# A two-layer RWKV, expert and attention kernel: the start of layer zero reordered, its slots found later, its scatter in two groups, and its head norm done by channel half with GpSimd's power

## The chip, the cores and the metric

One Trainium2 chip, all 8 NeuronCores. Each core runs the whole program on one of the eight batch entries (512 tokens of 256 channels); the cores do not talk to each other. The metric is the device time in microseconds of the slowest core for one execution.

## The reference, cut to what matters

Two layers. Layer zero is an RWKV mixer with 16 heads plus a top-2-of-8 expert network; layer one is a global and a local attention plus another expert network. The change touches layer zero alone.

```
xn = layernorm(x)
# mixer: dx = neighbours of xn (conv) - xn
t5 = tanh((xn + dx*maa_x) @ maa_w1)                     # five groups of 32
x_f = xn + dx*(maa_f + t5[f] @ maa_w2[f])               # f in w, k, v, r, g: five mixed inputs
gate = tanh-form of sigmoid(dx @ gate_w + gate_b)
r, k, v, g = x_r@Wr, x_k@Wk, x_v@Wv, silu(x_g@Wg)
w = exp(-exp(time_decay + tanh(x_w@decay_w1)@decay_w2))
y = r * (forward and backward decayed sums of k v)      # 16 values per head
y = headnorm(y over 16) * ln_w + ln_b                   # 16 heads of 16
mixer = (y*g) @ Wo
# experts: 2 of 8 by score, hidden 704
ffn = sum over the 2 experts of score * (silu(xn@W1)*(xn@W2))@W3
x = x + mixer + ffn
```

## The kernel before

Constants: `P` = 128 partitions, `T` = 512 tokens in `TT` = 4 tiles, `D` = 256 channels in `C2` = 2 halves, `STEPS` = 30, `NG` = 16 value groups, `PIECES` = 48, `Y_FROM` = 24. Every engine has its own hand-written program (`block.sync` for SP, which issues DMAs; `gpsimd` for POOL; `vector` for DVE; `scalar` for ACT; `tensor` for PE). Each engine works strictly in order, and semaphores with counts (`wait_ge`, `then_inc`) join them. Layer zero is a start, a loop of 30 steps, and an end.

**Start.** PE transposes `xn_tok` to `xnT`, computes the routing scores and `t5`, then runs projections `unit(n)` in the order of `UNITS`: `gate` (two halves), `v`, `tw`, `k`, `decay`, `r`, `g`. A projection is done with fp16 high and low parts, three matmuls for each product. The high part is a copy on ACT (`high_mixed`), the low part a subtraction: channel half 0 on DVE, half 1 on POOL (both called `low_mixed`). A mixed input is made by `mix` (PE, ten fp32 matmuls in the order of `MIXED`) and `mixed(i)` (DVE; it holds `low_mixed(i-1)` inside). Routing: `rank_scores` (DVE), `count_chosen` (PE, into bank 7), then `find_slots` (DVE, some twenty tiny operations after `mixed(0)`), which raises `routed` to 2 when `slot_id` is there (L653) and to 3 with `weight_row`. PE's `mix` waits for `routed` 2 before it overwrites bank 7. POOL's `scatter_tokens` (after its `low_mixed(0)`) issues eight indirect DMAs (L467) of `xn_tok` rows to `scratch_xg`, which SP has filled with zeros from the tile `zeros` (L331). The buffer `r` is the same memory as `xn_tok`: ACT's `unit` for `r` waits until all eight have landed. SP stores `v` to `scratch_v`, issues 24 loads of `v_rep` (L369), then loads the tokens of the first experts (L352) once the scatters have landed.

**Loop.** 15 jobs (8 experts and 7 spare jobs for experts with over 128 tokens), two steps each. At step `s` PE does `up(s)` (L1046), `down(s//2-1, s%2)` (L1072), `turn_hidden(s-1)` (L1057) and `sum_keys(n)` (L1092) twice in three steps; ACT does `silu_of` (L838), `copy_hidT` (L845), `copy_y`, `copy_xgT`; DVE does `piece(2s)`, `product(s)` (L671), `piece(2s+1)`. A value group is three pieces: two of two scans, and one that sums both directions (L699), forms the outer product of the next group (L681) and weighs by `r` (L705). Weights sit in `NW` = 3 buffers: SP loads jobs 0 to 7, POOL's `gather_weights(j)` (L475, L479) jobs 8 to 14, each once `up` or `down` of job `j-3` is done. POOL's own loop runs over steps and also holds four subtractions for layer one's weights (`FFN1_STEPS` = 22 to 25, L510): SP loads a quarter into `stage1` (L377), ACT makes the high half (L936), POOL the low one. SP's `load_consts1` at step 25 loads `down1` (1.5 MB, L384) and the rest of layer one's constants.

**End.** `gate_y(0)` (L711) is done at step 13, `gate_y(1)` at 25. At steps 25 and 26 PE turns all of `y` to tokens, ACT copies it to the memory of `kv` (L940); DVE takes the mean off (L719 to L723), squares and sums (L728, L730), ACT takes the square root (L944, two table loads), DVE the reciprocal and the product (L734, L736); PE turns it back at steps 29 and 30 (L1112), ACT applies `ln_w`, `ln_b` (L948), DVE multiplies by `g` (L742). After the loop PE does `mixer_out` (L1120) into banks 1 and 3. SP stores each job's output (L356), and after the last store POOL gathers two rows per token (L489), DVE combines them (L766) and layer one begins.

Of the kernel before, what the change touches and what calls it, by code (L numbers as in the profile page):

```python
# [21 lines left out]
P = 128  # L22
# [98 lines left out]
def layer_zero(nc, a, v_dram, xg_dram, yg_dram, keep):  # L121
    with ExitStack() as ctx:
# [17 lines left out]
        FFN1_STEPS = [Y_FROM + n for n in (-2, -1, 0, 1)]  # L140
        assert Y_FROM + 5 < STEPS
# [34 lines left out]
        zeros = sb("zeros", [P, D])  # L176
        fit = sb("fit", [P, 6, TT * E0])
        spill = sb("spill", [P, 4, E0])
# [45 lines left out]
        scanned_kv = kv[:].rearrange("p i j t -> p (i j t)")  # L224
        more, same = (fwd[:, 1].rearrange("p j t -> p (j t)")[:, n * TT * E0 * E0:(n + 1) * TT * E0 * E0] for n in range(2))
        y_tok = scanned_kv[:, 0:TT * D].rearrange("p (n d) -> p n d", d=K)
        y_sq = scanned_kv[:, TT * D:2 * TT * D].rearrange("p (n d) -> p n d", d=K)
        y_gated = scanned_kv[:, TT * D:2 * TT * D].rearrange("p (c t) -> p c t", c=C2)
# [84 lines left out]
        def _(sp):  # L313
# [4 lines left out]
            for f in range(4):  # L318
# [60 lines left out]
            def load_consts1():  # L379
# [4 lines left out]
                sp.dma_start(keep["down1"], a["ffn1_down"]).then_inc(consts1_in, 16)  # L384
# [13 lines left out]
            for s in range(STEPS + 2):  # L398
# [24 lines left out]
        def _(pool):  # L423
# [4 lines left out]
            pool.memset(zeros[:], 0.0).then_inc(zeroed, 1)  # L428
# [32 lines left out]
            def scatter_tokens():  # L461
                pool.wait_ge(routed, 2)
                pool.wait_ge(xn_made, TT)
                pool.wait_ge(xg_zeroed, 16)
                for k in range(2):
                    for t in range(TT):
                        pool.indirect_dma_start(  # L467
                            out=xg_dram, out_offset=bass.IndirectOffsetOnAxis(slot_id[:, k * TT + t:k * TT + t + 1], 0),
                            in_=xn_tok[:, t], in_offset=None).then_inc(scattered, 16)

            def gather_weights(j):
                row = bass.IndirectOffsetOnAxis(weight_row[:, j - E0:j - E0 + 1], 0)
                pool.wait_ge(routed, 3)
# [1587 lines left out]
```

## Time and profile before

| | us |
|---|---|
| runs before: median (lowest to highest) of 3 | 427.29 (417.44 to 428.83) |
| the profiled execution | 417.73 |
| its span on the slowest core (core 3) | 416.0 |
| spans of the eight cores | 407.6 to 416.0 |
| busy in the span: PE / DVE / ACT / POOL | 355.1 / 278.6 / 154.6 / 80.2 |
| mean DMA rate over the span | 145 GB/s |

The profile is one execution, shown for its slowest core, in microseconds from the span's first instruction. "L459" is line 459 of the kernel. A busy PE is not PE at its peak, since matmuls are pipelined and their ends are modelled. A timeline row gives the start, the time from the first to the last instruction that it merges, the engine, the line and operation, the tiles written and read, the count, and in brackets how long the engine was idle before and what released it.

### The profile page before, as it was taken

The page shows a single profiled execution, that of the slowest core. Times are in us where ns is not written, and L with a number is a line of the kernel's source. Part 1 is how long each engine was busy: PE and PEld are TensorE (multiplying, and loading weights), DVE is VectorE, ACT ScalarE, POOL GpSimd, SP SyncE. Part 2 cuts the span into 40 slices and gives each one's busy share as a digit, 9 for nine tenths or more (in the row PEclk, how much of TensorE's full clock was granted, in tenths as well). Part 3 has the DMA queues.
Part 4 walks back from the last instruction along what each step waited for, and adds up shares of the span by engine and source line. Part 5 has one row for each costly group of instructions (what it writes and reads, how often), then busy time and mean ns, then how long its engine had stood idle before and what let it go on. Part 6 is the DMA issues. An engine that isn't in the chain of part 4 may idle for free. (4 is left out here: it accounts for less than half of the span.)

```text
span 416.0 us, 5443 instructions; the slowest of 8 cores (407.6 to 416.0 us)
## 1 busy us (share of the span) xinstructions
PE 355.1 (85%) x1928; PEld 216.3 (52%) x1928; DVE 278.6 (67%) x439; ACT 154.6 (37%) x302; POOL 80.2 (19%) x80
## 2 busy tenths in 40 slices
PE   0885688989999999999869793299999999998996
PEld 0521235655666656666446472145534445867675
DVE  3879755999999999999912433649895334166012
ACT  1352363222212222122423430074386554366751
POOL 3375520000001222122474006330000000030000
PEclk9995699999999999999997897578999999999999
DMA  6995778899998899993499912100000000000001
GB/s 167 249 296 205 176 140 238 234 294 212 275 298 247 250 240 254 337 261 148 154 269 314 321 54 77 36 0 2 0 2 2 2 2 0 2 0 2 2 2 52
DMA packets 22107, 60.48 MB, mean 145 GB/s; under 512 B 6256, under 2 KB 12944, under 8 KB 20032
## 3 DMA queue, kind: packets, MB, share of 16 engines
q1 hardware_dynamic: 18864, 42.09, 36.9%
q0 software_dynamic: 2784, 17.70, 13.9%
q8 instruction: 16, 0.26, 0.3%
q10 hardware_dynamic: 432, 0.34, 0.3%
q14 instruction: 11, 0.09, 0.1%
HBM read 54.08 MB, written 6.03 MB: 144 GB/s over the span
## 5 line engine op out<-in xcount | busy, mean ns | idle before, releaser
L1046 PE MATMUL b_bank<-b_up_w,b_xgT 128*128 128x384 f32 (+2 forms) x300 | 83.2, 426 | 7.2 <-DMA b_up_w<-in_ffn_up,b_weight_row 6.6
L1046 PEld LDWEIGHTS b_bank<-b_up_w,b_xgT 128*128 128x128 f32 x300 | 55.2, 196 | 35.4 <-issue 11.5
L1072 PE MATMUL b_bank<-b_down_w,b_work 128*128 128x256 f32 x180 | 47.9, 394 | 0.3
L838 ACT ACTIVATE b_work<-b_bank 128x384 f32<-128x384 f32 (+1 forms) x30 | 13.9, 463 | 80.6 <-PE b_bank L1046 80.6
L1627 ACT ACTIVATE b_prob<-b_bank 128x384 f32<-128x384 f32 (+1 forms) x72 | 35.4, 542 | 14.5 <-PE b_bank L1809 14.3
L692 DVE TENSOR_TENSOR_SCAN b_fwd<-consts,b_kv 128x512 f32<-128x512 f32 x32 | 38.8, 1213 | 0.0
L694 DVE TENSOR_TENSOR_SCAN b_bwd<-b_kv,consts 128x511 f32<-128x511 f32 x32 | 38.3, 1196 | 0.0
L1072 PEld LDWEIGHTS b_bank<-b_down_w,b_work 128*128 128x128 f32 x180 | 31.2, 192 | 9.4 <-issue 6.3
L1092 PE MATMUL b_bank<-b_fwd,b_key_sum 128*128 128x512 f32 x64 | 30.9, 606 | 6.0 <-DVE b_fwd L705 6.0
L1706 PE MATMUL b_bank<-b_xh,ffn 128*128 128x512 f16 x96 | 31.5, 392 | 0.0
L671 DVE TENSOR_TENSOR b_work<-b_work,b_bank 128x384 f32<-128x384 f32 (+1 forms) x30 | 15.2, 506 | 24.0 <-ACT b_work L838 23.9
L1805 PE MATMUL b_bank<-b_qT,b_kz 96*128 96x192 f16 (+4 forms) x128 | 27.3, 273 | 2.2 <-ACT b_prob L1627 2.0
L964 PE MATMUL b_bank<-b_work 128*128 128x512 f16 x66 | 21.0, 487 | 5.2 <-issue 3.5
L1809 PE MATMUL b_bank<-consts 128*128 128x128 bf16 (+1 forms) x128 | 23.9, 230 | 0.0
L1759 PE MATMUL b_bank<-ffn,b_hid 128*128 128x256 f32 x96 | 22.7, 382 | 0.0
L699 DVE TENSOR_TENSOR b_fwd<-b_fwd,b_bwd 128x1024 f32<-128x1024 f32 x16 | 21.8, 1365 | 0.3
L845 ACT ACTIVATE b_work<-b_bank 128x384 f32<-128x384 f32 x30 | 14.7, 491 | 19.6 <-PE b_bank L1057 18.3
L681 DVE TENSOR_TENSOR b_kv<-consts,b_v_rep 128x1024 f32<-128x1024 f32 x16 | 19.5, 1219 | 3.5 <-ACT b_g L883 3.5
L475 POOL DMA_INDIRECT b_up_w<-in_ffn_up,b_weight_row x7 | 8.6, 1234 | 68.4 <-PE b_bank L1046 67.0
L479 POOL DMA_INDIRECT b_down_w<-in_ffn_down,b_weight_row x7 | 12.4, 1777 | 44.5 <-PE b_bank L1072 43.9
L1805 PEld LDWEIGHTS b_bank<-b_qT,b_kz 96*128 96x128 f16 x128 | 12.3, 97 | 16.4 <-ACT b_prob L1627 11.1
L1821 PE MATMUL b_bank<-b_prob,b_v 128*32 128x64 f32 (+5 forms) x352 | 20.1, 325 | 0.4 <-ACT b_prob L1627 0.2
(254 smaller groups left out, 560.9 us busy)
## 6 DMA issues: line engine op xcount, KB each, us to landing
b_up_w<-in_ffn_up SPq DMA_DIRECT2D x8, 1408.0 KB, 8.9
b_v_rep<-scratch_v SPq DMA_DIRECT2D x128, 64.0 KB
b_down_w<-in_ffn_down SPq DMA_DIRECT2D x8, 768.0 KB, 11.3
b_v_rep<-in_ffn_up SPq DMA_DIRECT2D x4, 768.0 KB, 6.7
scratch_xg<-b_zeros SPq DMA_DIRECT2D x1, 1920.0 KB, 14.5
b_xg<-scratch_xg SPq DMA_DIRECT2D x15, 128.0 KB
scratch_yg<-b_work SPq DMA_DIRECT2D x15, 128.0 KB
ffn<-in_ffn_down SPq DMA_DIRECT2D x1, 1536.0 KB, 19.1
```

What stands on the lines that cost most here:

```text
L692: dve.tensor_tensor_scan(fwd[:, n % 2, j, :], w[:, c, :], kv[:, n % 2, j, :], 0.0, ALU.mult, ALU.add).then_inc(scanned, 1)
L694: dve.tensor_tensor_scan(bwd[:, j, T - 2::-1], kv[:, n % 2, j, T - 1:0:-1], w[:, c, T - 1:0:-1], 0.0, ALU.add, ALU.mult).then_inc(scanned, 1)
L699: dve.tensor_tensor(fwd[:, n % 2], fwd[:, n % 2], bwd[:], ALU.add).then_inc(summed, 1)
L964: ins = pe.matmul(ps, ww, vv, start=first and n == 0, stop=last and n == 2)
L1046: ins = pe.matmul(ps[:, to:to + size], xgT[:, j % 2, c], up_w[:, j % NW, c, first:first + size], start=c == 0, stop=c == C2 - 1)
L1072: ins = pe.matmul(bank[6][:, 0:D], hidT[0:size, j % 2, m], down_w[0:size, j % NW, m], start=m == 0, stop=m == HT0 - 1)
L1092: ins = pe.matmul(bank[7][:], key_sum[:, K - 1 - value:K - 1 - value + P], fwd[:, n % 2, j], start=value == 0, stop=value == K - 1)
L1627: act.activation(prob[i % 2][:, heads[0]:heads[0] + len(heads), 0:width], src, ACT.Exp, scale=0.25).then_inc(s["exp_out"], 1)
L1706: ins = pe.matmul(ps, w, v, start=first and n == 0, stop=last and n == 2)
L1759: ins = pe.matmul(bank[4 + t // 2][:, t % 2 * D:t % 2 * D + D], hid[:, m, cols], down1[:, m], start=n == 0, stop=n == MT1 - 1)
L1805: pe.matmul(ps, kz[0:R6, h, i * P:(i + 1) * P], qT[0:R6, 2 * j + h // 2, start:start + width], start=True, stop=False)
L1809: ins = pe.matmul(ps[:, 0:masked], identb, mask[:, 0:masked], start=False, stop=True)
```

## The change

- The tile `zeros` goes. `scratch_xg` is zeroed by two DMAs from `bwd` (zero at that time), in long rows; DVE's first scan waits for them.
- PE runs the first five `mix` matmuls ahead of `unit(1)`. DVE copies the counts out of bank 7 (`keep_counts`) after `mixed(0)`; `find_slots` reads the copy and runs after `mixed(2)`. POOL scatters four tiles after `low_mixed(2)` and four after `low_mixed(3)`. `routed` has one more count.
- DVE begins the outer product once `decay` is out and waits for `r` in `weigh`.
- The head norm runs by channel half: half 0 at steps 13 to 15, half 1 at 25 to 27, in `xnT` and `tw`; `(var)^-0.5` is a power on POOL (`head_factors`) in place of ACT's Sqrt and DVE's reciprocal. `turn_back` is at steps 26 and 27, `gate_heads` at 27 and 28, and `mixer_out` at step 30, ahead of `down(14, 1)`, into banks 0 and 2.
- The four FFN1 subtractions move from POOL to DVE and to steps 24 to 27. POOL's loop runs over jobs alone.
- `down1` is loaded at step 15.

```diff
-        FFN1_STEPS = [Y_FROM + n for n in (-2, -1, 0, 1)]
+        FFN1_STEPS = [Y_FROM + n for n in (0, 1, 2, 3)]
+        HALF_MADE = [13, Y_FROM + 1]
+        TURN_BACK = [Y_FROM + 2, Y_FROM + 3]
+        NH = TT * HC
...
+        y_tok = [xnT[:, c].rearrange("p (n d) -> p n d", d=K) for c in range(C2)]
+        y_sq = tw[:].rearrange("p (n d) -> p n d", d=K)
...
-            sp.wait_ge(zeroed, 5)
-            sp.dma_start(xg_dram.rearrange("(j p) d -> p j d", p=P),
-                         zeros[:].rearrange("p (o d) -> p o d", o=1).broadcast_to([P, NJ, D])).then_inc(xg_zeroed, 16)
+            sp.wait_ge(vec_ready, 1)
+            sp.dma_start(xg_rows[:, 0:whole * VQ * T].rearrange("p (m n) -> p m n", m=whole),
+                         empty.rearrange("p (o n) -> p o n", o=1).broadcast_to([P, whole, VQ * T])).then_inc(xg_zeroed, 16)
+            sp.dma_start(xg_rows[:, whole * VQ * T:NJ * D], empty[:, 0:NJ * D - whole * VQ * T]).then_inc(xg_zeroed, 16)
...
-                sp.dma_start(keep["down1"], a["ffn1_down"]).then_inc(consts1_in, 16)
...
+                if s == 15:
+                    sp.dma_start(keep["down1"], a["ffn1_down"]).then_inc(consts1_in, 16)
...
             for i in range(len(MIX)):
                 low_mixed(i)
-                if i == 0:
-                    scatter_tokens()
-            for s in range(STEPS + 2):
-                j, odd = divmod(s + 3, 2)
-                if odd == 0 and E0 <= j < NJ:
-                    gather_weights(j)
-                if s in FFN1_STEPS:
-                    i = FFN1_STEPS.index(s)
-                    pool.wait_ge(ffn1_h_made, i + 1)
-                    pool.tensor_tensor(FFN1[i][2], stage1[:, i % 2], FFN1[i][1], ALU.subtract).then_inc(ffn1_l_made, 1)
+                if i in (2, 3):
+                    scatter_tokens(i - 2)
+            def head_factors(c):
+                pool.wait_ge(var_made, 2 + c)
+                pool.tensor_tensor(gn[:, 2, c * NH:(c + 1) * NH], gn[:, 1, c * NH:(c + 1) * NH], gn[:, 3, 0:NH], ALU.pow)\
+                    .then_inc(rstd_made, 1)
+            for j in range(E0, NJ):
+                if 2 * j - 5 > HALF_MADE[0] and 2 * j - 7 <= HALF_MADE[0]:
+                    head_factors(0)
+                gather_weights(j)
+            head_factors(1)
...
+            def keep_counts():
+                dve.wait_ge(route_ps, 2)
+                dve.tensor_copy(counts[:], bank[7][:, 64:64 + P // 2 + E0]).then_inc(routed, 1)
...
                 mixed(i)
                 if i == 0:
+                    keep_counts()
+                if i == 2:
                     find_slots()
...
-            dve.wait_ge(unit_out, unit_end["g"])
+            dve.wait_ge(unit_out, unit_end["decay"])
...
             for s in range(STEPS):
                 piece(2 * s)
-                if s == 13:
-                    gate_y(0)
-                if s == Y_FROM + 1:
-                    gate_y(1)
+                if s in HALF_MADE:
+                    gate_y(HALF_MADE.index(s))
                 product(s)
                 piece(2 * s + 1)
-                if s == Y_FROM + 2:
-                    center_heads()
-                if s == Y_FROM + 3:
-                    sum_squares()
-                if s == Y_FROM + 4:
-                    norm_heads()
-            gate_heads()
+                for c in range(C2):
+                    if s == HALF_MADE[c] + 1:
+                        center_heads(c)
+                        variance_heads(c)
+                    if s == HALF_MADE[c] + 2:
+                        norm_heads(c)
+                if s in FFN1_STEPS:
+                    i = FFN1_STEPS.index(s)
+                    dve.wait_ge(ffn1_h_made, i + 1)
+                    dve.tensor_tensor(FFN1[i][2], stage1[:, i % 2], FFN1[i][1], ALU.subtract).then_inc(ffn1_l_made, 1)
+                for c in range(C2):
+                    if s == TURN_BACK[c] + 1:
+                        gate_heads(c)
...
             unit(0)
+            pe.wait_ge(mixer_in, 16 * 5)
+            pe.wait_ge(t5_out, 2)
+            mix(MIXED[:5])
             unit(1)
             count_chosen()
-            pe.wait_ge(mixer_in, 16 * 5)
-            pe.wait_ge(t5_out, 2)
-            mix(MIXED[:8])
+            mix(MIXED[5:8])
...
-                if s in (Y_FROM + 1, Y_FROM + 2):
-                    turn_y(s - Y_FROM - 1)
-                if s in (Y_FROM + 5, Y_FROM + 6):
-                    turn_yn(s - Y_FROM - 5)
-            mixer_out()
+                if s in HALF_MADE:
+                    turn_y(HALF_MADE.index(s))
+                if s in TURN_BACK:
+                    turn_back(TURN_BACK.index(s))
+                if s == STEPS:
+                    mixer_out()
```

## Rows read from the trace of the kernel before

**Rows 1.** Page, span in 40 slices of 10.4 us.

```profile
DVE  3879755999999999999912433649895334166012
...
DMA  6995778899998899993499912100000000000001
```

**Rows 2.** Windows: us, busy (count) per engine, PEclk, DMA share, GB/s.

```profile
67.00:140.00 73.00, 70.34 (x283) 45.99 (x284) 72.02 (x73) 15.78 (x37) 1.14 (x1) 1.00 0.93 262
...
209.00:250.00 41.00, 34.12 (x136) 23.17 (x135) 11.33 (x15) 14.96 (x25) 11.39 (x6) 0.88 0.78 242
```

**Rows 3.** Timeline of PE, start: start, us, line, [idle before <- releaser].

```profile
35.90 3.77 PE L1005 MATMUL b_bank<-ffn 32*128 32x512 f32 x6 [5.69 <-DVE b_slot_id L653]
...
39.60 4.68 PE L964 MATMUL b_bank<-b_work 128*128 128x512 f16 x12
...
47.76 7.00 PE L964 MATMUL b_bank<-b_work 128*128 128x512 f16 x18 [3.48 <-issue]
...
65.95 0.44 PE L1081 MATMUL b_bank<-ident,b_xg 128*128 128x128 f32 x2 [0.69 <-ACT b_g L883]
66.96 2.82 PE L1046 MATMUL b_bank<-b_up_w,b_xgT 128*128 128x384 f32 x8 [0.56 <-ACT b_xgT L854]
```

**Rows 4.** Timeline of DVE, start.

```profile
32.10 0.28 DVE L622 SCALAR_TENSOR_TENSOR b_fit<-b_rank,b_sc 128x32 f32<-128x32 f32 x2
...
35.67 0.17 DVE L653 CAST b_slot_id<-b_slot_f 128x8 uint32<-128x8 f32 x1
...
36.79 1.40 DVE L580 SCALAR_TENSOR_TENSOR ffn<-b_bank,b_vecs,ffn 128x512 f32<-128x512 f32 x2
...
41.83 1.29 DVE L586 TENSOR_TENSOR b_fwd<-b_fwd,b_xnT 128x512 f32<-128x512 f32 x2
```

**Rows 5.** Timeline of POOL, start and end of layer zero.

```profile
8.20 1.03 POOL L445 TENSOR_TENSOR rstd<-var,minus_half 128x4 f32<-128x4 f32 x1 [5.39 <-DVE var L529]
...
36.15 1.21 POOL L467 DMA_INDIRECT scratch_xg<-consts,b_slot_id  x1 [2.08 <-DVE b_slot_id L653]
...
45.47 0.96 POOL L467 DMA_INDIRECT scratch_xg<-consts,b_slot_id  x1 [0.27 <-issue]
...
202.93 3.10 POOL L510 TENSOR_TENSOR ffn<-b_v_rep,ffn 128x1536 f16<-128x1536 f32 x1 [12.08 <-ACT ffn L936]
...
206.19 1.77 POOL L475 DMA_INDIRECT b_up_w<-in_ffn_up,b_weight_row  x1 [0.15 <-issue]
```

**Rows 6.** Timeline of PE, loop and end of layer zero.

```profile
142.70 0.55 PE L1057 MATMUL b_bank<-ident,b_work 128*128 128x128 f32 x3
...
218.88 5.49 PE L1046 MATMUL b_bank<-b_up_w,b_xgT 128*128 128x384 f32 x8 [3.68 <-DMA b_up_w<-in_ffn_up,b_weight_row]
...
233.79 4.54 PE L1046 MATMUL b_bank<-b_up_w,b_xgT 128*128 128x384 f32 x8 [2.91 <-DMA b_up_w<-in_ffn_up,b_weight_row]
...
249.04 3.72 PE L1120 MATMUL b_bank<-b_rwkv_wo,b_kv 128*128 128x256 f32 x16
```

**Rows 7.** Timeline of DVE, loop and end of layer zero.

```profile
145.24 0.68 DVE L711 SCALAR_TENSOR_TENSOR b_y<-b_gate,b_bank 128x512 f32<-128x512 f32 x1
...
203.21 0.49 DVE L671 TENSOR_TENSOR b_work<-b_work,b_bank 128x320 f32<-128x320 f32 x1 [0.90 <-ACT b_work L838]
203.61 3.50 DVE L699 TENSOR_TENSOR b_fwd<-b_fwd,b_bwd 128x1024 f32<-128x1024 f32 x1
...
227.19 1.22 DVE L719 TENSOR_REDUCE b_gn<-b_kv 128x64 f32<-128x1024 f32 x1 [0.48 <-ACT b_kv L940]
```

**Rows 8.** DMA issues: out<-in, queue, count, KB each, median us to landing.

```profile
b_up_w<-in_ffn_up,b_weight_row POOLq DMA_INDIRECT x7, 14.2
...
b_v_rep<-in_ffn_up SPq DMA_DIRECT2D x4, 768.0 KB, 6.7
...
ffn<-in_ffn_down SPq DMA_DIRECT2D x1, 1536.0 KB, 19.1
...
b_fwd<-scratch_yg,b_slot_id POOLq DMA_INDIRECT x8, 2.8
```

More of the change, by code:

```diff
@@ L175, in layer_zero @@
         p_row = sb("p_row", [P, 1])
-        zeros = sb("zeros", [P, D])
         fit = sb("fit", [P, 6, TT * E0])
+        counts = sb("counts", [P, P // 2 + E0])
         spill = sb("spill", [P, 4, E0])
@@ L427, in _ @@
             pool.memset(minus_half[:], -0.5).then_inc(zeroed, 1)
-            pool.memset(zeros[:], 0.0).then_inc(zeroed, 1)
+            pool.memset(gn[:, 3], -0.5).then_inc(zeroed, 1)
             pool.memset(ones[:], 1.0).then_inc(zeroed, 1)
@@ L459, in low_mixed, with scatter_tokens @@
                 pool.tensor_tensor(xf_l[i % NX][:, 1], xf[i % NX][:, 1], xf_h[i % NX][:, 1], ALU.subtract).then_inc(xf_l_made[1], 1)
-            def scatter_tokens():
-                pool.wait_ge(routed, 2)
+            def scatter_tokens(k):
+                pool.wait_ge(routed, 3)
                 pool.wait_ge(xn_made, TT)
[L464 to L469, printed above, removed]
+                pool.wait_ge(xg_zeroed, 16 * 2)
+                for t in range(TT):
+                    pool.indirect_dma_start(
+                        out=xg_dram, out_offset=bass.IndirectOffsetOnAxis(slot_id[:, k * TT + t:k * TT + t + 1], 0),
+                        in_=xn_tok[:, t], in_offset=None).then_inc(scattered, 16)
             def gather_weights(j):
                 row = bass.IndirectOffsetOnAxis(weight_row[:, j - E0:j - E0 + 1], 0)
-                pool.wait_ge(routed, 3)
+                pool.wait_ge(routed, 4)
                 pool.wait_ge(up_ps, 2 * (j - NW) + 2)
@@ L690, in scan @@
                     dve.wait_ge(summed, n)
+                else:
+                    dve.wait_ge(xg_zeroed, 16 * 2)
                 for j in some:
@@ L711, in gate_y, with center_heads @@
                 dve.scalar_tensor_tensor(y[:, c], gate[:, c], 1.0, bank[7][:], ALU.add, ALU.mult).then_inc(y_made, 1)
-            total, grstd = gn[:, 0], gn[:, 1]
             each = "p (n o) -> p n o"
-            def center_heads():
-                dve.wait_ge(yt_out, 2)
-                own.add(dve.reduce_sum(total, y_tok, AX))
+            def center_heads(c):
+                total = gn[:, 0, c * NH:(c + 1) * NH]
+                dve.wait_ge(yt_out, c + 1)
+                own.add(dve.reduce_sum(total, y_tok[c], AX))
                 own.settle()
@@ L1088, in sum_keys @@
                 if q == 0 and c:
-                    pe.wait_ge(y_made, c)
+                    pe.wait_ge(yt_out, c)
                 for j in range(VQ):
@@ L1094, in sum_keys, with turn_y, turn_back @@
                 ins.then_inc(y_ps, 1)
-            def turn_y(h):
-                pe.wait_ge(y_made, C2)
-                if h:
-                    pe.wait_ge(yt_out, h)
-                for t in range(2 * h, 2 * h + 2):
-                    for c in range(C2):
-                        ins = pe.transpose(bank[7][:, t % 2 * D + c * P:t % 2 * D + (c + 1) * P],
-                                           y[:, c, t * P:(t + 1) * P], ident[:])
-                    ins.then_inc(yT_ps, 1)
-            def turn_yn(c):
-                pe.wait_ge(yn_made, 1)
-                if c:
-                    pe.wait_ge(prod_made, STEPS - 1)
-                tokens = y_tok.rearrange("p n d -> p (n d)").rearrange("p (t n) -> p t n", n=D)
-                for t in range(TT):
-                    ins = pe.transpose(bank[7 * (1 - c)][:, t * P:(t + 1) * P], tokens[:, t, c * P:(c + 1) * P], ident[:])
+            def turn_y(c):
+                pe.wait_ge(y_made, c + 1)
+                for t in range(TT):
+                    ins = pe.transpose(bank[7][:, t * P:(t + 1) * P], y[:, c, t * P:(t + 1) * P], ident[:])
+                ins.then_inc(yT_ps, 1)
+            def turn_back(c):
+                pe.wait_ge(yn_made, c + 1)
+                pe.wait_ge(yt_out, C2 + c)
+                for t in range(TT):
+                    ins = pe.transpose(bank[7][:, t * P:(t + 1) * P], xnT[:, c, t * P:(t + 1) * P], ident[:])
                 ins.then_inc(yT_ps, 1)
```

70 lines of the change are left out of this document (32 added, 38 removed).

## The prediction

> **What bounds the kernel now.** I read the page's slices first: VectorE (DVE) stands at nine tenths from about 70 to 205 us, then falls to 1 and 2 while DMA is full again [rows 1]. So there are three stretches: a start up to 67 us with no engine full, a loop whose bound is DVE, and an end of layer zero that waits. The windows give the sizes: DVE is busy 72.0 of the 73 us from 67 to 140, and only 11.3 of the 41 us from 209 to 250, with the clock at 0.88 there [rows 2].
>
> Then the timelines, engine by engine. In the start TensorE (PE) sits idle 5.69 us for the slot ids and 3.48 us more before the `tw` and `k` projections; the first expert matmul starts at 66.96 [rows 3]. DVE shows why: `find_slots` runs from 32.10 to 36.79, between the first and the second mixed input [rows 4]. The second gap is POOL's: its low halves wait behind eight scatters, 36.15 to 46.4 [rows 5], although the trace only calls it "issue". At the end PE waits 3.68 and 2.91 us for gathered expert weights, and both times the next up projection runs at the lower of the two clock levels for a while: 5.49 and 4.54 us [rows 6]. POOL shows the cause: the gather of job 13 is issued at 206.19 behind a subtraction that waited 12.08 us for an FFN1 half [rows 5]; its source buffer had been free since `up(21)`, some 190 us. After PE's last work comes a fixed chain (store, gather the outputs, combine, layer one from 267 us) that the change leaves alone, so whatever moves the last `down` moves the end.
>
> **Start.** `find_slots` leaves the path to the first mixed input's consumers: 36.79 - 32.10 = 4.7 us [rows 4]. Five mixing matmuls go ahead of `unit(1)`, whose six matmuls are half of a row of twelve that took 4.68 us: 2.3 us at that row's clock, about 2 at the full one [rows 3]. `keep_counts` adds one copy, 0.2 us (the 0.17 us cast is as small) [rows 4]. So the `v` projection, at 39.60 before, can start near 39.60 - 4.7 - 2 + 0.2 = 33.1.
>
> But the slots are now found after the third mixed input, and something else is late: the tokens. The third mixed input ended at 41.83 + 1.29 = 43.1 with the slots inside it; now 43.1 - 6.5 = 36.6. Slot ids follow 3.7 us later (32.10 to 35.84), at 40.3 [rows 4]. Eight scatters took 10.3 us, 1.28 each [rows 5]: the first four run 40.6 to 45.7. Then POOL's low half of the fourth mixed input (ready about 46, taken as 1.2 us), then four more, 47.1 to 52.2. That is 5.8 us later than the 46.4 of before, and it now ends the start: ScalarE's copy of `r` overwrites the tokens and waits for all scatters, and so does the load of expert 0's tokens on SP. With 2.8 us for the scatter to land (the row of the indirect output gather) that is 55.0. The load has no landing row; between 2.8 and 6.7 us (an FFN1 half, six times the size) I take 5 [rows 8], then turning and copying them 1.0 us (65.95 to 66.96) [rows 3]: 61 to 62. The projections `g` behind `r` need about as long. I take 62, so **-5 us**; bounds -8 (both land at once) and 0 (behind the `v_rep` loads, whose 24 issues stand ahead of it on SP). DVE may now begin the outer product earlier, but its first `product` still needs the first up projection, so that gives nothing. The zeros for `scratch_xg` go out in fewer, longer rows: hidden, and needed only at the first scatter.
>
> **Loop.** DVE has no idle time, so what is added counts in full. Half the head norm moves into steps 14 and 15: half of two reductions, two 1024-wide element operations and the product with the factor, each 1.22 us whole (the row of `L719` [rows 7]), so 5 x 0.65, and two tiny ones of 0.2: **+3.7 us**. The reciprocal and the Sqrt with its two table loads vanish, but they lay in the idle end. PE gets `turn_y(0)` in step 13: it has turned `hidT` by 142.70 + 0.55 [rows 6] and would wait for `gate_y(0)`, 145.24 + 0.68 [rows 7]: 2.7 us. That lag is the same that DVE's 3.7 us would make two steps on, so it is not added; but a stall of 2.91 us cost clock before, 4.54 against the 2.74 us of a full-clock projection (the size implied by half of 5.49) [rows 6]. I put **+0.8** for it, bounds 0 and 2.7.
>
> POOL now takes `pow` of 32 columns while DVE is full; a `pow` of four columns took 1.03 us [rows 5]. DVE's own summing took 3.50 us instead of 1.22 [rows 7] while POOL subtracted for 3.10 us [rows 5]. The Trainium skill ("SBUF — State Buffer", Who interferes with whom) says that a DVE instruction with two SBUF inputs contends with a GpSimd instruction that reads SBUF, the loser being fully blocked; the 3.50 us agree. By that rule each `pow` could hold DVE for its length. My bounds for it, from the rows alone, are 0 and 4 us (32 columns at the pace of four would be 8, but 1536 columns of a subtraction took 3.1); I take 0.
>
> Weights, though, are prefetched three deep and the loop never waits for them. The 1.5 MB `down1` load at step 15 is worth 1.5 MB / 242 GB/s = 6 us of DMA [rows 2], ahead of `v_rep` loads that have two groups in hand, some 17 us (sixteen groups fill about 140 us); cost 0.
>
> **End.** The FFN1 subtractions leave POOL. DVE's 3.50 us sum returns to 1.22, and the 0.9 us in front of it that ScalarE's conversion held up go: **-3.2** [rows 7]. The gathers of jobs 13 and 14 are issued as soon as PE frees the buffers, near 191 and 201, and need 14.2 us [rows 8], long before 215 and 229. Both stalls go, 3.68 + 2.91 = **-6.6**, and with them the slow projections, 2.75 + 1.80 = **-4.5** [rows 6]. DVE takes four subtractions of 1536 columns, about 1.8 us each at the pace of `L719` [rows 7]; DVE is idle 30 of 41 us there, so hidden, if the loads come: each has 6.7 us to landing and a step or more in hand. Three turns of four transposes on PE replace two that lay in the open; one is about 0.6 us (three transposes took 0.55 [rows 6]), so +0.6, and `turn_back(1)` waits, by my count of DVE's queue (subtraction, `product`, norm), about 1 us for the norm: **+1.6**.
>
> `mixer_out` moves from behind the last `down` to in front of it. Before, it ran at 249.04, in the shadow of the output store and gather. Now `down(14, 1)` stands behind its 3.72 us [rows 6] instead of behind the short wait for `hidT` that it fills, one copy with its hand-over, about 0.6: **+3.1** on the path.
>
> Sum: -5 + 3.7 + 0.8 - 3.2 - 6.6 - 4.5 + 1.6 + 3.1 = -10.1. The profiled execution took 417.73 us (416.0 of them span), level with the fastest of the three runs shown (417.44) and 2% under their median, 427.29. 417.7 - 10.1 = 407.6.
>
> **Rivals.** *The start gives nothing*: the tokens land behind the `v_rep` loads and the scatter is simply later. For it: the scatter ends 5.8 us later, DMA is busy. Against it: 1.5 MB of `v_rep` is about 6 us of DMA, and it starts 6 us earlier too. Then 407.6 + 4 = 412.
> *The stalls stay*: the transfers, not POOL's order, set them. For it: DMA is full from 208 to 239 [rows 1], and the Trainium skill ("DMA: Bandwidth & Descriptors", Issuing engines are not separate DMA queues) says that DMAs from all engines interleave on the same 16 engines. Against it: from 187 to 208 the DMA digits are 3 and 4 [rows 1], room that the earlier gathers can use. If half of 11.1 us stays with the load of `down1` disturbing the loop by 3: 416.
> *Slower*: DVE now waits in order for each FFN1 half, with `product` queued behind it, and PE behind that; loads 2 and 3 start only after subtractions 0 and 1. With 6.7 us to landing nothing waits. With the 19.1 us that `down1` took in that stretch [rows 8], the first subtraction is 10 us late and the third 15: 407.6 + 15 = 422. It decides from about 11 us to landing on, and turns the sign above some 16.
> *Better*: scatters and tokens land at once and no clock is lost: 403.
>
> **How the numbers follow.** Forecast 0.50, start gives nothing 0.20, stalls stay 0.14, slower 0.08, better 0.08. The range 401 to 417 leaves out the slower case and the outer tails. About 2% is what can be told from no change: below 409.4 is faster. That takes 0.42 of the forecast's 0.50, all of the better and 0.10 of the start's: 0.60 faster, 0.32 within 2%, 0.08 slower.
>
> **What would show it.** The first expert matmul near 62 with ScalarE's `r` copy waiting for scatters; DVE full from there on; PE idle about 2.7 us in step 13; no wait on `b_up_w` past 190; `mixer_out` ahead of the last `down`; layer one's first turn about 10 us earlier. I am wrong if tokens come late, if PE still waits for weights at jobs 13 and 14, or if DVE waits for ScalarE's FFN1 halves.

## The result, and the profile after

The changed kernel took 422.49 us (median of 6 runs, 420.09 to 433.58) against 417.12 for the kernel before on the same chip: ratio 1.0125, 95% interval 1.0076 to 1.0174. It is a little slower, by 1.2%, where 407.6 was forecast. The profiled execution took 423.24 us with a span of 421.5 (before: 417.73 and 416.0), so it shows the difference, 5.5 us. Ratios here and below leave out executions in which one die of the chip ran at a lower granted clock; the FFN1-only kernel (e2) has one undisturbed execution left, so it stands with a time and no interval, and the traces of e3 and e8 are of disturbed executions.

The page's slices of after, and two windows (columns as in [rows 2]):

```profile
DVE  4899747999999997999726302649896344266012
...
PEclk9998989999999899999979697568999999999999
DMA  6994877999999869998897302100000000000001
```

```profile
67.00:140.00 73.00, 68.79 (x282) 44.91 (x280) 72.83 (x73) 16.60 (x39) 2.89 (x2) 1.00 0.96 263
209.00:250.00 41.00, 31.39 (x124) 21.95 (x123) 14.67 (x19) 13.85 (x22) 7.84 (x2) 0.83 0.59 176
```

DVE is still full in the loop (72.8 of 73 us). DMA empties earlier than before [rows 1], its share from 209 to 250 falls from 0.78 to 0.59 [rows 2], yet the clock there is lower, 0.83 instead of 0.88. The end of layer zero waits for something else now.

TensorE's timeline (start, us, line, [idle before <- releaser]), start, loop and end:

```profile
56.31 4.16 PE L978 MATMUL b_bank<-b_work 128*128 128x512 f16 x12 [3.07 <-ACT consts L903]
...
62.16 2.82 PE L1060 MATMUL b_bank<-b_up_w,b_xgT 128*128 128x384 f32 x8 [0.56 <-ACT b_xgT L872]
...
141.19 1.12 PE L1113 MATMUL b_bank<-ident,b_y 128*128 128x128 f32 x4 [2.73 <-DVE b_y L724]
142.10 3.94 PE L1060 MATMUL b_bank<-b_up_w,b_xgT 128*128 128x384 f32 x8
...
203.74 2.74 PE L1060 MATMUL b_bank<-b_up_w,b_xgT 128*128 128x384 f32 x8
...
217.41 1.11 PE L1113 MATMUL b_bank<-ident,b_y 128*128 128x128 f32 x4 [3.01 <-DVE b_y L724]
218.31 5.08 PE L1060 MATMUL b_bank<-b_up_w,b_xgT 128*128 128x384 f32 x8
...
235.83 1.11 PE L1120 MATMUL b_bank<-ident,b_xnT 128*128 128x128 f32 x4 [6.02 <-DVE b_xnT L749]
236.74 4.41 PE L1060 MATMUL b_bank<-b_up_w,b_xgT 128*128 128x384 f32 x8
...
249.43 3.62 PE L1128 MATMUL b_bank<-b_rwkv_wo,b_y 128*128 128x256 f32 x16
252.89 1.65 PE L1086 MATMUL b_bank<-b_down_w,b_work 128*128 128x256 f32 x6
272.97 2.35 PE L1867 MATMUL b_bank<-ident,b_xn 128*128 128x128 f32 x8 [18.43 <-DVE b_xn L1334]
```

Read against [rows 3, 6]: the first expert matmul starts at 62.16 and not 66.96. Both waits for gathered weights are gone. In their place stand 3.01 us before `turn_y(1)` and 6.02 before `turn_back(1)`, and behind each a slowed projection as before, 5.08 and 4.41 us for eight matmuls that take 2.75 where the granted clock is full. From the first up projection to that of job 12 ("the loop" below) 203.74 - 62.16 = 141.6 us pass, before 134.4. From there to the end of the last `down` ("the end") it is 50.8, before 47.8. So start, loop and end changed by -4.8, +7.2 and +3.0, and what follows by +0.2: 5.6 us, the whole difference at layer one's first turn (267.38, now 272.97).

These are two different cores, though: the slowest before is core 3, the slowest after core 1. The eight cores begin their loops at 64.1 to 67.0 us before, core 3 last of all, and at 62.1 to 64.5 after. Their means are 65.4 and 63.2 for the start, 134.4 and 141.2 for the loop, 45.0 and 45.8 for the end, so over all cores the three changed by -2.2, +6.8 and +0.8. On one and the same core 3 the first expert matmul moved from 66.96 to this (a line of core 3 after):

```profile
64.45 2.82 PE L1060 MATMUL b_bank<-b_up_w,b_xgT 128*128 128x384 f32 x8 [0.56 <-ACT b_xgT L872]
```

What these waits stand behind is in the timelines of DVE and POOL:

```profile
157.46 1.20 DVE L706 TENSOR_TENSOR_SCAN b_bwd<-b_kv,consts 128x511 f32<-128x511 f32 x1
161.33 0.69 DVE L749 TENSOR_TENSOR b_xnT<-b_xnT,b_gn 128x512 f32<-128x512 f32 x1 [2.67 <-POOL b_gn L509]
...
205.00 1.22 DVE L711 TENSOR_TENSOR b_fwd<-b_fwd,b_bwd 128x1024 f32<-128x1024 f32 x1
...
215.00 1.76 DVE L822 TENSOR_TENSOR ffn<-b_v_rep,ffn 128x1536 f16<-128x1536 f32 x1 [7.05 <-ACT ffn L954]
216.67 0.68 DVE L724 SCALAR_TENSOR_TENSOR b_y<-b_gate,b_bank 128x512 f32<-128x512 f32 x1
...
235.08 0.69 DVE L749 TENSOR_TENSOR b_xnT<-b_xnT,b_gn 128x512 f32<-128x512 f32 x1 [4.96 <-POOL b_gn L509]
```

```profile
153.76 1.91 POOL L483 DMA_INDIRECT b_down_w<-in_ffn_down,b_weight_row  x1 [12.33 <-PE b_bank L1086]
155.69 5.61 POOL L509 TENSOR_TENSOR b_gn<-b_gn 128x32 f32<-128x32 f32 x1
...
228.16 6.89 POOL L509 TENSOR_TENSOR b_gn<-b_gn 128x32 f32<-128x32 f32 x1 [13.02 <-DVE b_gn L745]
```

The power of 32 columns (L509) takes 5.61 and 6.89 us, and DVE waits for both. `gate_y(1)` (L724) stands in DVE's order behind the first FFN1 subtraction (L822), which waited 7.05 us for ScalarE's conversion; that conversion in turn waited for its load:

```profile
213.48 1.48 ACT L954 ACTIVATE ffn<-b_v_rep 128x1536 f16<-128x1536 f32 x1 [4.63 <-DMA b_v_rep<-in_ffn_up]
```

```profile
b_v_rep<-in_ffn_up SPq DMA_DIRECT2D x4, 768.0 KB, 9.7
...
ffn<-in_ffn_down SPq DMA_DIRECT2D x1, 1536.0 KB, 9.6
...
b_up_w<-in_ffn_up,b_weight_row POOLq DMA_INDIRECT x7, 12.9
```

An FFN1 half now takes 9.7 us from issue to landing (median; 6.7 before [rows 8]).

### The profile page after: what moved, and what is told of

It is laid out like the page before. It is cut to its first block and busy times, and to the rows that moved or that the text cites. A ratio compares the mean times of both kernels' runs of the same rounds, so it can differ in the third digit from the quotient of the medians.

```text
span 421.5 us, 5470 instructions; the slowest of 8 cores (414.0 to 421.5 us)
## 1 busy us (share of the span) xinstructions
PE 351.5 (83%) x1928; PEld 216.7 (51%) x1928; DVE 282.2 (67%) x451; ACT 151.9 (36%) x299; POOL 80.8 (19%) x78
## 5 line engine op out<-in xcount | busy, mean ns | idle before, releaser
L1060 PEld LDWEIGHTS b_bank<-b_up_w,b_xgT 128*128 128x128 f32 x300 | 56.3, 200 | 29.1 <-issue 12.9
L704 DVE TENSOR_TENSOR_SCAN b_fwd<-consts,b_kv 128x512 f32<-128x512 f32 x32 | 39.7, 1240 | 0.0
L978 PE MATMUL b_bank<-b_work 128*128 128x512 f16 x66 | 18.5, 434 | 9.7 <-ACT consts L903 6.1
L711 DVE TENSOR_TENSOR b_fwd<-b_fwd,b_bwd 128x1024 f32<-128x1024 f32 x16 | 19.6, 1222 | 0.2
L718 DVE TENSOR_TENSOR b_fwd<-b_fwd,consts 128x1024 f32<-128x1024 f32 x16 | 19.5, 1220 | 0.0
```

The costliest lines, as they stand in the source:

```text
L704: dve.tensor_tensor_scan(fwd[:, n % 2, j, :], w[:, c, :], kv[:, n % 2, j, :], 0.0, ALU.mult, ALU.add).then_inc(scanned, 1)
L711: dve.tensor_tensor(fwd[:, n % 2], fwd[:, n % 2], bwd[:], ALU.add).then_inc(summed, 1)
L1060: ins = pe.matmul(ps[:, to:to + size], xgT[:, j % 2, c], up_w[:, j % NW, c, first:first + size], start=c == 0, stop=c == C2 - 1)
```

## The experiments

The traces of all eight cores tell more than the slowest alone, so each run is also given by its loop and its end, lowest to highest over the eight cores of the profiled execution. The kernel before, run beside each batch, had medians of 415.0 to 417.1, so ratios compare better than times (times here are medians of the executions that the ratio rests on).

| kernel | us | ratio to before, 95% | loop | end |
|---|---|---|---|---|
| before | 417.1 | | 134.4 | 43.2 to 47.8 |
| after | 421.6 | 1.0125 (1.0076 to 1.0174) | 139.8 to 141.6 | 43.9 to 50.8 |
| e1 start only | 414.5 | 0.994 (0.987 to 1.0011) | 134.4 | 38.6 to 48.7 |
| e2 FFN1 only | 409.6 | one run | 134.4 | 34.7 to 42.1 |
| e3 after, multiplication for power | 415.3 | 0.9961 (0.9936 to 0.9987) | 138.8 to 139.9 | 37.6 to 44.2 |
| e4 after, `mixer_out` last | 418.4 | 1.0038 (0.9986 to 1.0091) | 139.7 to 141.6 | 41.6 to 47.5 |
| e5 = e1 + e2 | 408.1 | 0.9832 (0.9765 to 0.9899) | 134.4 | 34.7 to 43.5 |
| e6 = e5, subtraction later | 414.0 | 0.9981 (0.9948 to 1.0013) | 134.4 | 43.0 to 47.5 |
| e7 after, subtraction later | 419.8 | 1.0166 (1.0037 to 1.0294) | 139.7 to 141.6 | 44.3 to 45.3 |
| e8 after, three mends | 418.4 | 1.0087 (1.0057 to 1.0117) | 138.5 and up | 40.3 to 46.4 |
| e9 = e3 + e4 + e7 | 411.2 | 0.9893 (0.9857 to 0.9928) | 138.1 to 138.9 | 37.0 to 40.4 |
| e10 after, norm of half 0 later | 422.2 | 1.0179 (1.0077 to 1.0281) | 138.2 to 139.0 | 44.2 to 50.4 |
| e11 = e5, halves a step later | 406.8 | 0.9792 (0.9709 to 0.9876) | 134.4 | 36.8 to 39.6 |
| e12 = e3 + e4, halves a step later | 411.6 | 0.9907 (0.9871 to 0.9944) | 138.1 to 140.4 | 38.6 to 42.3 |
| e13 = e12, constants behind | 406.0 | 0.9755 (0.9686 to 0.9823) | 138.1 to 138.9 | 35.0 on all |
| e14 = e11, constants behind | 403.3 | 0.9703 (0.9635 to 0.9771) | 134.4 to 135.0 | 34.7 to 38.1 |
| e15 = e13 with the power, norm of half 0 later | 413.4 | 0.9926 (0.9905 to 0.9947) | 138.2 to 139.0 | 40.1 to 42.1 |

**e1, e2: one part each.** The kernel before with only the start part (the reordered `mix`, `keep_counts`, `find_slots` after the third mixed input, the scatter in two groups), and with only the FFN1 part:

```diff
-        FFN1_STEPS = [Y_FROM + n for n in (-2, -1, 0, 1)]
+        FFN1_STEPS = [Y_FROM + n for n in (0, 1, 2, 3)]
-                    pool.tensor_tensor(FFN1[i][2], stage1[:, i % 2], FFN1[i][1], ALU.subtract)
+                    dve.tensor_tensor(FFN1[i][2], stage1[:, i % 2], FFN1[i][1], ALU.subtract)
+                if s == 15:
+                    sp.dma_start(keep["down1"], a["ffn1_down"]).then_inc(consts1_in, 16)
```

> The kernel before with the start's part of the change alone: mixing ahead of the second gate projection, the counts kept, the slots found after the third mixed input, the scatter in two groups, the zeros from the scan buffer, the outer product begun after decay. Theory A (the changed kernel's first expert matmul came 4.8 us earlier, 62.16 against 66.96, and what came after lost it again): the loop starts near 62, and the rest keeps the lead: about 412 against 417 of the kernel before, ratio 0.988. Rival B (an earlier loop only makes the end wait longer, since the end waits for transfers): first expert matmul near 62 too, but 416 to 417.

> The kernel before with one part of the change alone: the four FFN1 subtractions on DVE at steps 24 to 27 and the load of down1 at step 15, so that POOL's gathers wait for PE alone. The head norm and the start are as before. Theory A: the gathers of jobs 13 and 14 go out near 191 and 201, PE waits for no weights; DVE waits about 7 us for the first FFN1 half with the gating of the second half of y behind it: 7 us gained in all, about 410. Rival B (the transfers, not the order, set the end): PE or DVE waits as long for something else, 416 to 419.

e1 measured 414.5, between theory and rival, and its interval just includes no change. Its 2.6 us are about what the start part gives at the first expert matmul: there the mean over the eight cores is 63.1, against 65.4 before. (In e2, whose start is that of before, it is 65.2; in all fifteen traces with the new start 61.9 to 64.0.) The 4.8 us of the expectation compared the latest core of before with an early one of after. The waits for gathered weights remain, up to 3.4 us. e2 measured 409.6 in one execution, with no wait for weights on any core: POOL's order had been their cause, as the forecast said. The rival in which DMA sets those waits falls.

**e3, e4: the power and `mixer_out`, in the changed kernel.**

```diff
-    pool.tensor_tensor(gn[:, 2, ...], gn[:, 1, ...], gn[:, 3, 0:NH], ALU.pow)
+    pool.tensor_tensor(gn[:, 2, ...], gn[:, 1, ...], gn[:, 3, 0:NH], ALU.mult)
-                if s == STEPS:
-                    mixer_out()
+            mixer_out()
```

> The changed kernel with a multiplication in place of the two powers of 32 columns on POOL (so the head norm is scaled by the wrong factor; nothing else is left out). Theory A (the powers, 5.61 and 6.89 us in the trace of the changed kernel, are what DVE and PE wait for): DVE loses its idle 2.67 us in the loop and 4.96 us at the end, PE's 6.02 us wait shrinks to about 1 and the slow projection behind it (4.41 us) goes back to 2.74: 9 us in all, about 412.5 against 421.6 of the changed kernel. Rival B (the wait is for POOL's queue, gathers ahead of it, and not for the power): 0 to 2 us. Rival C (the head work in the full loop and DVE's waits for FFN1 halves are the loss): 2 to 3 us.

> The changed kernel with mixer_out back behind the last down projection. Theory A (its 3.6 us stand on the path to the last store): 3 us less than the changed kernel, about 418.5. Rival B (the residual's sum now comes late for the first combine): 0 to 1 us.

e3, which leaves the head norm with a wrong factor: 6.3 us less, loop 138.8, where the forecast had 134.4 + 4.5 = 138.9. That is theory A in kind, 2.7 us short of its 9: on the two cores with the longest end TensorE now waits 4.1 and 4.2 us at `turn_y(1)`, behind the FFN1 halves. The diff's first pair of lines is e3, the rest e4. The same operation as a multiplication took 0.39 to 1.10 us in the loop and 0.25 or 1.69 at the end, over the eight cores; as a power 5.61 to 6.32 and 5.46 or 6.89. e4: 3.2 us less, theory A; the forecast's term was 3.1.

**e5, e6, e7: do the parts add, and what does DVE's order cost.** e6 and e7 are e5 and the changed kernel with one edit:

```diff
-                if s in FFN1_STEPS:
-                    i = FFN1_STEPS.index(s)
+                if s - 1 in FFN1_STEPS:
+                    i = FFN1_STEPS.index(s - 1)
                     dve.wait_ge(ffn1_h_made, i + 1)
```

> The kernel before with two parts of the change: the start (first expert matmul about 5 us earlier) and the FFN1 subtractions on DVE with down1 loaded at step 15; the head norm and mixer_out as before. Fast times so far: before 417.05, the start alone 414.45 (-2.6), the FFN1 part alone 409.64 in one fast run (-7.4). Theory A, the two parts touch different stretches and add: 417.05 - 2.6 - 7.4 = 407, first expert matmul near 62, loop (first up projection to that of job 12) 134.4, no wait for gathered weights at the end. Theory B, the earlier start is lost again because the same DMA traffic meets it later: 409 to 411.

> As the kernel before (start and FFN1 parts), but DVE takes each FFN1 subtraction one step later, so that gate_y(1) is not queued behind a subtraction that waits for ScalarE's converted half. In the changed kernel that queue gave TensorE a wait of 3.01 us and an up projection of 5.08 instead of 2.74. Theory A, TensorE's wait there comes from DVE's order: the wait falls from 3.1 to under 1.5, the projection behind it to about 3, time 3 to 5 us under the kernel beside it, 402 to 404. Theory B, ScalarE's own queue holds the path (its silu stands behind the conversion that waits for the load): wait unchanged somewhere near, time within 1 us of the kernel beside it.

> The changed kernel with only the order of DVE's FFN1 subtractions put one step later. Theory A, the wait for FFN1 halves is on the path: TensorE's 3.01 us wait ahead of turn_y(1) and 2.34 us of slow projection go, 4 to 5 us less than the changed kernel, about 417. Theory B, the head norm's power on GpSimd is the later arrival anyway, so what is saved at turn_y(1) comes back as a longer wait at turn_back(1): 420 to 422, and that wait grows from 6.02.

e5: 408.1, 1.7% under before, where e1 and e2's one execution add up to 2.4%: short of the sum, and within the intervals. e6 went the wrong way, 5.9 us up, which neither theory had. The wait before `turn_y(1)`, 0.9 to 1.1 us on two cores in e5, did go. But the loads of halves 2 and 3 wait for subtractions 0 and 1, so they are let go later, and ScalarE, in order, stands before the last half with its Sqrt and silu behind it (its timeline in e6):

```profile
229.89 1.48 ACT L946 ACTIVATE ffn<-b_v_rep 128x1536 f16<-128x1536 f32 x1 [8.67 <-DMA b_v_rep<-in_ffn_up]
231.39 1.28 ACT L954 ACT_TABLE_LOAD   x1
232.68 0.35 ACT L954 ACTIVATE b_gn<-b_gn,b_eps 128x64 f32<-128x64 f32 x1
233.05 1.28 ACT L848 ACT_TABLE_LOAD   x1
234.34 0.49 ACT L848 ACTIVATE b_work<-b_bank 128x384 f32<-128x384 f32 x1
```

TensorE then waited 5.0 to 7.2 us for that silu on all eight cores. e7: the 3.01 us wait is gone on every core, and 5.7 to 6.8 us stand at `turn_back(1)`: theory B. Its times, 419.3 to 424.9, show no gain clear of noise over the changed kernel.

**e8: three mends at once.** Subtraction later, `mixer_out` last, and ScalarE's Sqrt with DVE's reciprocal of 32 columns for the power:

```diff
+                if s - 1 in HALF_MADE:
+                    act.wait_ge(var_made, 2 + c)
+                    act.activation(gn[:, 2, ...], gn[:, 1, ...], ACT.Sqrt).then_inc(rstd_made, 1)
+                own.add(dve.reciprocal(factor, factor))
```

> The changed kernel with the three places mended that the trace names: the subtractions one step later on DVE, the head norm's factor by ScalarE's Sqrt and DVE's reciprocal of 32 columns in place of the power on GpSimd, and mixer_out behind the last down projection. Theory A, these three are all that separates the changed kernel from the forecast: loop 138.8 (the power's wait of 2.67 gone), the waits of 3.01 and 6.02 under 1.5 each, and mixer_out's 3.3 us off the path: 421.6 - 2.7 - 4 - 7 - 3.3 = 404.6, range 403 to 408. Theory B, the Sqrt's table loads hold ScalarE's silu up in the loop and at the end: 410 to 413, with waits on ScalarE instead.

418.4, so theory A falls by 14 us, and theory B, which has the mechanism, is 5 us too low. The trace of its core 6 (clock 0.949) shows the Sqrt behind the conversion of a half that came late, and two table loads of 1.28 us around it; TensorE waited 4.69 us at the same turn as with the power:

```profile
216.26 1.48 ACT L954 ACTIVATE ffn<-b_v_rep 128x1536 f16<-128x1536 f32 x1 [1.95 <-DMA b_v_rep<-in_ffn_up]
217.76 1.28 ACT L962 ACT_TABLE_LOAD   x1
219.05 0.23 ACT L962 ACTIVATE b_gn<-b_gn 128x32 f32<-128x32 f32 x1
```

**e9, e10: the terms together, and the power moved out of DVE's way.** e10's one edit is `s == HALF_MADE[c] + 3 - c` for `+ 2` ahead of `norm_heads(c)`.

> The changed kernel with three terms taken out together: a multiplication instead of the power on GpSimd (so the head norm's factor is not the reference's), the FFN1 subtractions one step later on DVE, and mixer_out behind the last down projection. Alone they gave 6.3, 1.8 and 3.2 us off the changed kernel's 421.6. Theory A, these are the steps of the forecast that failed, and nothing else separates the kernel from it: loop 138.8, TensorE waits under 1.5 us at turn_y(1) and turn_back(1), last down projection 36 to 38 us after the first up projection of job 12, 404 to 407. Theory B, the FFN1 loads, let go one step later by the later subtractions, make ScalarE and with it TensorE wait further on, as in the kernel of the start and FFN1 parts with the same delay: 409 to 412.

> The changed kernel with only the product of head-norm half 0 moved one step later on DVE (its result is not wanted for some ten steps). Theory A, the loop's 2.8 us beyond the forecast are DVE standing behind the GpSimd power of 32 columns: loop 141.6 falls to 138.8, DVE's wait of 2.67 gone, and the scans beside the power still last 1.2 us each; time 2 to 3 us under the changed kernel, about 419. Theory B, the power holds DVE or slows its neighbours rather than merely coming late: loop stays over 140.5.

e9: 411.2, theory B, with 2.5 to 3.5 us left at a turn on every core. e10: the loop fell to 138.2 to 139.0 as theory A said, though the time of the slowest core did not, 422.2: one core again met both waits at the end (50.4 us). Beside the power DVE's scans kept their length (e10, POOL and DVE):

```profile
156.64 5.61 POOL L509 TENSOR_TENSOR b_gn<-b_gn 128x32 f32<-128x32 f32 x1
```

```profile
157.28 1.22 DVE L704 TENSOR_TENSOR_SCAN b_fwd<-consts,b_kv 128x512 f32<-128x512 f32 x1
158.41 1.19 DVE L706 TENSOR_TENSOR_SCAN b_bwd<-b_kv,consts 128x511 f32<-128x511 f32 x1
159.64 1.23 DVE L711 TENSOR_TENSOR b_fwd<-b_fwd,b_bwd 128x1024 f32<-128x1024 f32 x1
```

**e11, e12: the halves a step later, loads where they were.**

```diff
-        FFN1_STEPS = [Y_FROM + n for n in (0, 1, 2, 3)]
+        FFN1_STEPS = [Y_FROM + n for n in (1, 2, 3, 4)]
-                if s + 1 in FFN1_STEPS[:2]:
-                    load_ffn1(FFN1_STEPS.index(s + 1))
+                if s + 2 in FFN1_STEPS[:2]:
+                    load_ffn1(FFN1_STEPS.index(s + 2))
```

> The kernel before with the start and FFN1 parts (408.1 us, 1.7% under before), and here conversion and subtraction of every FFN1 half one step later, the first two loads issued where they were. Theory A, what remains open at the end is ScalarE waiting 2.8 and 5.0 us for FFN1 halves with its silu queued behind: the later step gives the loads time, end of layer zero (first up projection of job 12 to last down) at 35 to 37 on all cores instead of 35 to 43.5, 404 to 406. Theory B, the later step lets go of the two staging buffers later, so halves 2 and 3 come later by as much and the wait is met near the last projections: 408 to 414.

> The changed kernel with a multiplication for the power on GpSimd (so the head norm's factor is not the reference's), mixer_out behind the last down projection, and conversion and subtraction of every FFN1 half one step later with the first two loads issued where they were. Beside it stands the kernel with the same first two edits and only the subtraction later: 411.2 us, TensorE waiting 2.5 to 3.5 us at a turn of head-norm half 1 on every core, with ScalarE waiting 5.8 and 3.2 us for FFN1 halves ahead of it. Theory A, that rest of the wait is the FFN1 halves' late landing (9.7 us and not 6.7): the waits at the turns fall under 1.5 us, first up projection of job 12 to last down 35 to 37 us instead of 37 to 40.4, time 406 to 409, where the forecast's sum without mixer_out's 3.1 would be 404.5. Theory B, the rest is DVE's own queue (five operations of the norm and a subtraction of 1.75 us behind the turn): wait stays at 2.5 or more, 410 to 412.

e11: 406.8, between the theories. The longest end fell from 43.5 to 39.6, but the mean over the cores only from 38.9 to 38.7, and the interval overlaps that of e5, so a gain of this edit by itself is not shown; on all but one core 2.7 to 3.8 us of wait for ScalarE stand before a late `down`. e12: the waits at the turns fell to 0.9 to 1.6 us, as A said, but the time stayed at 411.6, as B said. The wait had moved on: 2.5 to 4.6 us for ScalarE before the `down` of job 14. SP's queue says why (e12; the last row's buffer had been free since 222.8):

```profile
217.49 0.33 SPq L381 DMA_DIRECT2D b_v_rep<-in_ffn_up  x1
218.31 0.33 SPq L389 DMA_DIRECT2D consts<-in_norm_w  x1
...
229.17 0.43 SPq L389 DMA_DIRECT2D consts<-in_c_sel  x1
229.64 0.42 SPq L381 DMA_DIRECT2D b_v_rep<-in_ffn_up  x1
```

Eighteen loads of layer one's constants (2 to 384 KB each), 11.3 us of issuing, stood ahead of the last half.

**e13, e14, e15: the constants behind the last half, and the power put back.** The edit is `if s == Y_FROM + 2` for `+ 1` ahead of `load_consts1()`.

> The kernel with a multiplication for the power (so the head norm's factor is not the reference's), mixer_out last and the FFN1 halves one step later, and here SyncE issues layer one's eighteen constants behind the load of the last FFN1 half instead of ahead of it. Theory A, SyncE's queue held the last half back: it is issued near 223 instead of 229.6, ScalarE's wait of 5.4 us and TensorE's of 2.5 to 4.6 go, first up projection of job 12 to last down 35 to 37 us on all cores, time 407 to 408.5. Theory B, the transfer itself is slow there because DMA is busy, and takes the longer to land for going out earlier: 410 to 412.

> The kernel before with the start part, the FFN1 subtractions on DVE with conversion and subtraction one step later, and here the constants of layer one behind the load of the last FFN1 half. Theory A, TensorE's waits of 2.2 to 3.8 us for ScalarE go: 403.5 to 405, end 35 to 37 us. Theory B, no gain, 406 to 407, or the constants come too late for layer one and the time rises above 407.

> The changed kernel with its computation whole: the power on GpSimd as in the change, but the product of head-norm half 0 one step later, the FFN1 halves one step later, layer one's constants behind the last half, and mixer_out last. With a multiplication in place of the power it took 406.0. Theory A, the power of half 1 lies in the open for its length: TensorE waits 5 to 6.5 us at turn_back(1) (0.9 at the turn of the other kernel) and the projection behind it runs at the lower clock, 4 to 5 us instead of 2.75: loop 138.8, end 41 to 43 on every core, 412 to 414. Theory B, with the other waits gone there is room for the power beside TensorE's projections: 406 to 409.

e13: 406.0, 5.6 us off e12 by this one line, and an end of 35.0 us on every core, with 0.91 us at `turn_back(1)` as TensorE's only wait of that size in it. e14: 403.3, the fastest, 3% under before and 4% under the changed kernel (0.9703 / 1.0125 = 0.958); against e11 the waits fell to 2.1 us or less and the mean end from 38.7 to 35.3, while the intervals of the two times overlap. e15 is the change whole, with the order mended: 413.4, theory A. The power costs 413.4 - 406.0 = 7.4 us: on core 0 a wait of 5.96 instead of 0.91, the turns 0.5 longer, and 4.08 instead of 2.75 for the projection behind them, 6.9 together.

```profile
229.26 1.11 PE L1120 MATMUL b_bank<-ident,b_xnT 128*128 128x128 f32 x4 [5.96 <-DVE b_xnT L749]
230.16 4.08 PE L1060 MATMUL b_bank<-b_up_w,b_xgT 128*128 128x384 f32 x8
```

## Why the prediction was wrong, step by step

- **Start, -5: the mechanism right, the size not; 62.16 was luck.** On the slowest core after, the `v` projection began at 33.22 (33.1 forecast) and ScalarE's copy of `r` waited 2.96 us for the scatter, 2.2 to 5.3 over the eight cores. But the 4.8 us from 66.96 to 62.16 join the latest core of before with nearly the earliest of after. Core by core the gain is 2.2 us in the mean (from 4.0 down to a loss of 0.3), and core 3, from whose rows the term was worked out, went to 64.45. The rival "the start gives nothing" falls too; about half of the term is what the runs show.
- **Loop, +4.5: right as far as it went.** With the power's lateness taken out (e3, e9, e10, e12, e13) it is 138.1 to 139.0 against 134.4, with few cores up to 140.4. TensorE's stall at `turn_y(0)` was 2.73 us (2.7 forecast), the projection behind it 3.94 instead of 2.74. In e13 three of the four cores on which that projection kept its 2.75 us have a loop of 138.1, and the four on which it was slowed 138.7 to 138.9: the forecast's 3.7 and its 0.8, each by itself.
- **The power, taken as 0: the step that failed.** It was priced only as a possible hold on DVE, and its own length never entered the chain variance, power, product, turn. The text had the length in hand, "32 columns at the pace of four would be 8", and dropped it for the pace of a subtraction; it is 5.61 to 6.89 on the slowest core and 5.46 to 6.89 over all. In the loop it cost 1.6 to 2.8 us (139.8 and 141.6 against 138.1 and 138.8), at the end the "about 1 us for the norm" became 6.02 plus 1.7 of clock. Put back into the mended kernel it cost 7.4 (e15).
- **Weight stalls, -6.6 and -4.5: the mechanism right.** No core waits for gathered weights once POOL's subtraction is gone (e2, e5, after). The size was read from the slowest core alone: the other seven waited at most 2.7 and 1.9 us there, six of them 2.4 to 3.8 for ScalarE's copy ahead of a turn instead. The sum over both stalls held for one core of eight.
- **FFN1 subtractions on DVE, "hidden": wrong in its condition.** "With 6.7 us to landing nothing waits" took a median of before; the landing became 9.7, and on the slowest core DVE waited 7.05 and 4.90 us in order, TensorE 3.01 and 2.34 through the clock. The point from which it decides, "about 11 us", was too high: ScalarE was ready for the first half some 6 us after its issue (202.51 to 208.85). This is the rival "slower" in a small form, given 0.08, and a wait that the text itself names as a sign of being wrong. Its 422 is close to the measured time by luck: its mechanism is worth about a third of its 15 us here, and the power, which it does not have, makes up the rest. The other seven cores of that execution wait 0.9 us at most there, and removing it alone shows no gain clear of noise (e7). Once the power was gone the halves' lateness still cost 411.2 - 406.0 = 5.2 us (e9, e13).
- **`mixer_out`, +3.1: right,** 3.2 measured (e4).
- **DVE's sum, -3.2: right in the row,** 1.22 us instead of 3.50 (L711).

The account on the slowest core closes: the forecast's end was -9.6; with 3.01 + 2.34 at `turn_y(1)` and (6.02 - 1) + 1.67 at `turn_back(1)` it is +2.4, measured +3.0. With those mended and `mixer_out` last (e13) the forecast's own terms give 407.6 - 3.1 = 404.5, measured 406.0; the 1.5 us are mostly the start's missing part, since e13's slowest core begins its loop at 64.50 and not at 62. The whole miss, 421.6 - 407.6 = 14.0 us, divides by the same runs: about 7.2 for the power, with the subtraction's place in DVE's order (421.6 to 411.2 in e9, less 3.2 for `mixer_out`), 5.2 for the halves and SP's order (e9 to e13), 1.5 for the start.

Of the two rules of the Trainium skill that the prediction weighed, one did not show: by "SBUF — State Buffer", Who interferes with whom, DVE's instructions with two SBUF inputs contend with a GpSimd instruction that reads SBUF, and beside 5.61 us of power the scans took 1.19 to 1.22 us as elsewhere (e10), so for this instruction the measurement decides. By the other, "DMA: Bandwidth & Descriptors", Issuing engines are not separate DMA queues, DMAs of different issuers run on the same 16 engines; the later landing of the halves beside the gathers fits that, but no run here isolates it. The same section of the Trainium skill calls the sequencer's time to initiate a DMA "usually small relative to the DMA itself"; here eighteen loads held SP for 11.3 us, and the half behind them landed in about 5 (e12).

Left open: which transfers make an FFN1 half land at 9.7 us rather than 6.7. The record narrows it down. The first two halves landed in 4.3 to 8.2 us over the eight cores before, in 4.4 to 8.5 with the start part alone (e1), and in 4.7 to 17.2 with the FFN1 part alone (e2). That part sets them beside the gathers: on the slowest core after, the weight gathers go out at 201.97 and 203.51 and the loads at 202.51 and 203.59, while before the gather of job 13 went out at 206.19 [rows 5], when both had landed. So the order that freed the gathers probably slowed the halves; no run moves one without the other.

## What to carry to other kernels

When an operation moves to another engine, put its whole length into the chain of the values it makes, and scale it from the nearest row of the same operation, not of a cheaper one. An in-order engine that waits for a load holds all that is queued behind it, so count the time from issue to need, in the DMA-issuing queue too: one block of loads ahead of a needed one cost 5.6 us (e12, e13). A landing time read from the old order need not hold in the new one (6.7 us, then 9.7). Size a gain over all cores and on the same core, because the slowest core of before and the slowest after meet different waits: the start's 4.8 us were 2.2.

## What the runs showed of the hardware that was not expected

- GpSimd's power scales with its columns: 0.55 us for 1, 0.89 for 3, 1.03 for 4, and 5.45 to 6.90 for 32, where a multiplication of the same 32 took 0.25 to 1.70. What sets the length within these ranges is open: the power took 5.61 and 6.32 right behind another instruction, and 5.46 and 6.89 after 7 to 13 us of idling. GpSimd's spans are rough.
- In the changed kernel a stall of TensorE of 2.7 to 6.2 us was mostly followed by a projection that ran at the lower level of the clock (1.2 GHz) for part of its length (3.9 to 5.1 us instead of 2.75), so that the wait cost 1.2 to 2.3 us more than itself. The length of the wait alone does not decide: behind 2.65 us at `turn_y(0)` two cores kept 2.75 us, and in e4 one core took 4.20 us behind a wait of 1.62. Behind the 0.91 us of e13 no projection was slowed.
- Delaying the reader of a double buffer by one step raised the time by 5.9 us (e6), although the wait it aimed at went away.
